# Shared expert of the last four tiles as four blocks of a seventeenth expert

**Profile.** How to read it: one execution, slowest core, us unless ns; L and a number is a source line. 1 busy time by engine, 2 the same in 40 slices (tenths; PEclk the granted TensorE clock), 3 DMA queues, 4 the chain that set the end, 5 groups by cost and what they waited for, 6 DMA issues and landing times.

```text
span 1086.7 us, 17583 instructions
## 1 busy us (share of the span) xinstructions
PE 1063.2 (98%) x5719; PEld 932.2 (86%) x5719; DVE 449.6 (41%) x980; ACT 378.4 (35%) x705; POOL 582.1 (54%) x577
## 2 busy tenths in 40 slices
PE   9999999999999999999999999999999999999993
PEld 7888888888888888788799999999999999999992
DVE  5356433436643435873433322333233333322225
ACT  4234332215332223422233333333333333333334
POOL 4020410013004005367788996989388994988763
PEclk9999999999999999999999999999999999999997
DMA  6200355540007797158875679666455664699988
GB/s 215 98 19 1 103 197 194 215 134 21 1 2 252 254 326 236 30 190 303 318 239 165 187 187 255 178 176 178 131 159 165 178 178 128 163 217 220 219 155 239
DMA packets 90722, 185.42 MB, mean 171 GB/s; under 512 B 12560, under 2 KB 40976, under 8 KB 89488
## 3 DMA queue, kind: packets, MB, share of 16 engines
q10 hardware_dynamic: 26944, 88.22, 24.0%
q1 hardware_dynamic: 46928, 58.06, 18.7%
q0 software_dynamic: 16768, 38.02, 15.7%
HBM read 136.03 MB, written 89.98 MB: 208 GB/s over the span
## 4 chain that ended last, share of the span: by engine, by line
PE 55%; DVE 3%; ACTq 0%; ACT 0%; issue 0%; POOL 0%; DVEq 0%
PE ps L1345 50%; PE ps L1696 3%; PE ps L1711 2%; DVE bst L1318 1%; DVE scratch L1250 0%; DVE crow L1163 0%; ACTq L782 0%; DVE small L1168 0%; DVE crow L1159 0%; ACT acc L937 0%; DVE crow L1174 0%; DVE bag L1321 0%; ACTq L79 0%; DVE R L955 0%; DVE crow L1179 0%
## 5 line engine op out<-in xcount | busy, mean ns | idle before, releaser
L1345 PE MATMUL ps<-R 128*128 (+2 forms) x4683 | 1002.2, 368 | 2.9 <-DVE R L955 2.8
L1345 PEld LDWEIGHTS ps<-R 128*128 128x128 f32 (+1 forms) x4683 | 815.8, 188 | 117.7 <-issue 7.5
L955 DVE TENSOR_TENSOR R<-ps,R 128x512 fp32r<-128x512 f32 (+1 forms) x282 | 181.9, 651 | 421.8 <-ACT R L878 257.6
L517 POOL TENSOR_TENSOR R<-raw,R 128x352 fp32r<-128x352 f32 (+2 forms) x165 | 171.4, 1039 | 12.9
L515 POOL TENSOR_TENSOR R<-raw,ones 128x352 fp32r<-128x352 f32 (+2 forms) x165 | 144.6, 877 | 55.5 <-PE ps L1345 36.4
L478 POOL TENSOR_TENSOR R<-raw,ones 128x512 fp32r<-128x512 f32 x27 | 29.2, 1081 | 264.5 <-PE ps L1345 214.0
L596 POOL DMA_INDIRECT acc<-expert_rows_dram,pos x64 | 99.5, 1555 | 19.9 <-issue 18.3
L611 ACT ACTIVATE R<-ps 128x512 fp32r<-128x512 f32 x124 | 70.3, 596 | 92.4 <-PE ps L1521 46.2
L859 ACT ACTIVATE R<-ps 128x512 fp32r<-128x512 f32 x79 | 47.3, 598 | 145.6 <-PE ps L1696 145.6
L888 ACT ACTIVATE scratch<-ps,small 128x512 f32<-128x512 f32 x79 | 54.4, 688 | 97.2 <-PE ps L1345 80.4
L562 POOL DMA_INDIRECT sorted_tokens_dram<-acc,pos x64 | 64.8, 1012 | 40.8 <-DVE pos L1210 21.9
(11 more groups left out here) (150 smaller groups left out, 499.2 us busy)
## 6 DMA issues: line engine op xcount, KB each, us to landing
raw<-in_L_ffn_w_routed_dram SPq DMA_DIRECT2D x128, 176.0 KB, 2.7
R<-sorted_tokens_dram ACTq DMA_DIRECT2D x79, 260.0 KB, 3.3
sorted_tokens_dram<-_attn_hidden_states_dram ACTq DMA_DIRECT2D x5, 4095.0 KB, 14.9
expert_rows_dram<-scratch ACTq DMA_DIRECT2D x79, 256.0 KB, 4.0
raw<-in_L_ffn_w_routed_dram SPq DMA_DIRECT2D x32, 256.0 KB, 3.3
acc<-_attn_hidden_states_dram SPq DMA_DIRECT2D x23, 256.0 KB, 4.5
raw<-in_L_attn_c_attn_w_dram SPq DMA_DIRECT2D x17, 256.0 KB, 6.0
acc<-shared_rows_dram POOLq DMA_DIRECT2D x16, 256.0 KB, 15.9
```

The source lines that it names most:

```text
L517: nc.gpsimd.tensor_tensor(lo, src, hi.bitcast(f32), ALU.subtract).then_inc(fw_lo, 1)
L955: nc.vector.tensor_tensor(dst, src, hi.bitcast(f32), ALU.subtract).then_inc(done, 1)
L1345: ins = nc.tensor.matmul(dst, lhs(a), rhs(b_), start=first and i == 0, stop=last and i == 2)
```

**Timings so far.**

| what | us |
|---|---|
| time, median of three runs (lowest to highest) | 1086.93 (1086.43 to 1087.89) |
| profiled execution: time, and its span | 1088.47, 1086.7 |
| TensorE busy | 1063.2 (98%) |
| GpSimd busy | 582.1 (54%) |
| VectorE busy | 449.6 (41%) |
| ScalarE busy | 378.4 (35%) |
| TensorE's last product ends, by the timeline | 1069.13 |

**Task.**

```python
x = layernorm(x + attention(x))          # x: (2, 1024, 512), fp32
scores = sigmoid(x @ gate_w.T) + gate_b  # 16 experts, top 4 of each token
shared = (silu(x @ w1s) * (x @ w3s)) @ w2s                # hidden size 352
routed = sum over the 4 experts e: p[e] * (silu((x @ w1[e]) * (x @ w3[e])) @ w2[e])
out = layernorm(x + shared + routed)
```

**Modification.** The shared expert of tiles 12 to 15 is no longer computed with the others. Only its first unit remains there, since the router's logits are in it. Those four tiles are stored to DRAM and come back as blocks 79 to 82, of an expert 16 whose weights are the shared ones; GpSimd splits them like those of any other expert. The result of a late block is added to its tile by VectorE. Statistics and norms of tiles 0 to 13 are placed between the late blocks. Some waits are merged or moved: the wait for the scatters that the early blocks need goes from block 2 to block 1.

```diff
+    NBS = NBLK - 1
+    SHD = SHC * NBS
+    EARLY_T = NBS * (SEQ // NBB) // P
+    LATE = TILES - EARLY_T
...
+    NBT = MAXB + LATE
...
+        NORM_GROUPS = [(0, 8), (8, 14), (14, 15), (15, 16)]
+        BY_POOL = [0, 1, 2, 3, 4, 8, 9, 10]
...
-            for e in range(1, NE):
+            for e in range(1, NE + 1):
                 if e == 1:
-                    pool.wait_ge(h_mm, SHU)
+                    pool.wait_ge(h_mm, SHD)
...
-                for t in range(TILES):
+                for t in list(range(EARLY_T, TILES)) + list(range(EARLY_T)):
...
-            shared_silu(3)
+            act.wait_ge(x1_ok, 2 * TB - TB // 2)
+            act.wait_ge(x1a_ok, TB // 2)
+            for j in range(LATE):
+                act.dma_start(x1_dram[j * P:(j + 1) * P, :], acc[:, EARLY_T + j, :]).then_inc(x1_st, 16)
...
             def load_block(b):
...
-                if b == 1:
-                    act.wait_ge(sc_st[1], 16 * TILES + 16)
-                elif b == 2:
+                elif b == 1:
 
                     for k, needed in enumerate(landed):
                         act.wait_ge(sc_st[k + 1], needed)
                         nc.scalar.activation(gate[:, k:k + 1], ones[:, :], ACT.Copy).then_inc(warm_ok, 1)
                 elif b == EARLY:
-                    for k in range(2, TOPK):
+                    for k in range(1, TOPK):
                         act.wait_ge(sc_st[k], 16 * TILES + 16)
...
+                    j = b - MAXB
+                    act.wait_ge(x1_st, 16 * LATE)
+                    act.dma_start(xrows[b % 4][:, 0:D], x1_dram[j * P:(j + 1) * P, :]).then_inc(xs_ld[b % 4], 16)
...
-                nc.scalar.activation(z[b % 2][:, 0:HID], bank(5 * (b % 2))[:, 0:HID], ACT.Copy).then_inc(z_cp, 1)
+                nc.scalar.activation(z[b % 2][:, 0:HID], bank(5 * (b % 2))[:, 0:HID], ACT.Copy if b < MAXB else ACT.Silu).then_inc(z_cp, 1)
...
+                if b == MAXB + 1:
+                    out_root(0)
+                elif b == MAXB + 2:
+                    out_norms(0, range(5, 8))
+                elif b == MAXB + 3:
+                    out_root(1)
+            out_norms(1, range(11, 14))
             out_root(2)
...
+            def late_add(j):
+
+                b, t = MAXB + j, EARLY_T + j
+                dve.wait_ge(blk_done, b + 2)
+                dve.wait_ge(g_ld[t], added(t))
+                nc.vector.tensor_tensor(acc[:, t, :], bank(4 + 3 * (b % 2)), acc[:, t, :], ALU.add).then_inc(late_ok, 1)
...
+            for b in range(NBT + 1):
+                if b > MAXB + 1:
+                    late_add(b - MAXB - 2)
+                if b:
+                    block_h_lo(b - 1)
+                if b < NBT:
+                    block_mul(b)
+                if b + 1 < NBT:
+                    block_x_lo(b + 1)
+                    if b + 1 < MAXB:
+                        block_weight(b + 1)
+
+                if b == MAXB:
+                    out_stats(0, 4)
+                elif b == MAXB + 1:
+                    out_stats(4, 8)
+                    out_variance(0)
+                elif b == MAXB + 2:
+                    out_factors(0)
+                    out_stats(8, 12)
+                elif b == MAXB + 3:
+                    out_stats(12, 14)
+                    out_variance(1)
...
-            hidden(4, ranks_at(3))
-            pe.wait_ge(h3_ok, 1)
-            third(3)
+            hidden(4)
             pe.wait_ge(fw_lo, 8)
-            pe.wait_ge(h1_cp, 5)
-            hidden(5)
+            pe.wait_ge(h1_cp, 3)
+            hidden(5, ranks_at(1))
...
-            hidden(10)
-            down(8)
-            hidden(11)
-            down(9)
-            down(10)
...
-            down(11)
+            down(SHD - 1)
...
-            for b in range(MAXB + 1):
+            for b in range(NBT + 1):
```

More of the change, by code:

```diff
@@ L44, in post_ln_attention_moe_kernel @@
     PAD = SHC * P - HSH
-    SHU = SHC * NBLK
+    NBS = NBLK - 1
+    SHD = SHC * NBS
+    EARLY_T = NBS * (SEQ // NBB) // P
+    LATE = TILES - EARLY_T
     assert NE <= PAD <= P
@@ L58, in post_ln_attention_moe_kernel @@
     INIT_COPIES = -(-MAXB * P // INIT_ROWS)
+    NBT = MAXB + LATE
+    assert HSH == HID
     EARLY = 8
@@ L75, in post_ln_attention_moe_kernel @@
     ys_dram = nc.dram_tensor("expert_rows_dram", (MAXB * P, D), f32, kind="Internal").ap()
+    x1_dram = nc.dram_tensor("late_tokens_dram", (LATE * P, D), f32, kind="Internal").ap()
     sh_dram = nc.dram_tensor("shared_rows_dram", (TILES * P, D), f32, kind="Internal").ap()
@@ L149, in post_ln_attention_moe_kernel @@
         SW2[SHC - 1] = view(35840, 2, D)
-        HB = [view(at, 2, BLK) for at in (34816, 24576)]
+        HB = [view(at, 2, BLK) for at in (24576, 34816)]
         W1_AT, W3_AT, W2_AT = 0, 2 * KD * HID, 4 * KD * HID
@@ L189, in post_ln_attention_moe_kernel @@
         z = [small[:, s, 0:HPAD] for s in range(2)]
-        STAGED = [0, 4, 5, 0, 1, 4, 5, 0, 0, 1, 2, 4, 0, 1, 2, 3]
+        STAGED = [3, 4, 5, 0, 1, 4, 5, 3, 0, 1, 2, 3]
         def staged(t):
@@ L259, in post_ln_attention_moe_kernel @@
         rt_step, iota_ok, m_ok, rk_mm, rk_rd = (sem(n) for n in ("rt_step", "iota_ok", "m_ok", "rk_mm", "rk_rd"))
-        pos_ok, tab_ok, zpad_ok = sem("pos_ok"), sem("tab_ok"), sem("zpad_ok")
-        xs_init, ys_init = sem("xs_init"), sem("ys_init")
+        pos_ok, tab_ok = sem("pos_ok"), sem("tab_ok")
+        rows_init, x1_st, late_ok = sem("rows_init"), sem("x1_st"), sem("late_ok")
         sc_st = [sem(f"sc_st{k}") for k in range(TOPK)]
@@ L360, in shared_rows, with added @@
             return (PAD, 0) if c == 0 else (0, c * P - PAD)
-        UNITS = [(nb, 0) for nb in range(NBLK)] + [(nb, c) for nb in range(NBLK) for c in range(1, SHC)]
+        UNITS = [(nb, 0) for nb in range(NBLK)] + [(nb, c) for nb in range(NBS) for c in range(1, SHC)]
         assert SHC == 3
-        UNIT_BANKS = [(0, 2), (1, 4), (3, 5), (6, 2), (0, 1)] + [((3, 0), (1, 2))[u % 2 == 0] for u in range(5, SHU)]
-        H_ORDER = [0, 1, 2, 4, 3] + list(range(5, SHU))
+        UNIT_BANKS = [(0, 2), (1, 4), (3, 5), (6, 2), (0, 1)] + [((3, 0), (1, 2))[u % 2 == 0] for u in range(5, len(UNITS))]
+        H_ORDER = [u for u in range(len(UNITS)) if u != NBS]
+        assert len(H_ORDER) == SHD
+        def added(t):
+            return 16 * (TOPK + (t < EARLY_T))
         def down_unit(d):
             return UNITS.index(divmod(d, SHC))
-        E0_AT = {2: [0], 3: [1], 4: [2], 5: [3], 6: [4], 7: [5], 8: [6, 7], 9: [8], 10: [9, 10]}
-        NORM_GROUPS = [(0, 6), (6, 11), (11, 16)]
-        BY_POOL = [3, 4, 5, 9, 10, 13]
+        E0_AT = {2: [0], 3: [1, 2], 4: [3, 4], 5: [5, 6], 6: [7, 8], 7: [9, 10]}
+        NORM_GROUPS = [(0, 8), (8, 14), (14, 15), (15, 16)]
+        BY_POOL = [0, 1, 2, 3, 4, 8, 9, 10]
         block = ctx.enter_context(nc.Block())
@@ L443, in _ @@
                 sp.dma_start(raw[r:P, 2, :], w2_shared[h:h + P - r, :]).then_inc(wraw_ld[2], 16)
-            for e in range(NE):
+            for e in range(NE + 1):
                 for i in range(PIECES):
@@ L450, in _ @@
                         kind, k = divmod(i, KD)
-                        rows = (w1_routed, w3_routed)[kind][e, k * P:(k + 1) * P, :]
+                        src = (w1_routed, w3_routed)[kind][e] if e < NE else (w1_shared, w3_shared)[kind]
+                        rows = src[k * P:(k + 1) * P, :]
                         sp.dma_start(raw[:, n % 3, 0:HID], rows).then_inc(wraw_ld[n % 3], 16)
@@ L455, in _ @@
                         m = LAST_ROWS if k == HC - 1 else P
-                        sp.dma_start(raw[0:m, n % 3, :], w2_routed[e, k * P:k * P + m, :]).then_inc(wraw_ld[n % 3], 16)
-            for t in (0, 1, 3, 2, 4, 5, 6, 7, 9, 8, 10, 11, 12, 13, 14, 15):
+                        src = w2_routed[e] if e < NE else w2_shared
+                        sp.dma_start(raw[0:m, n % 3, :], src[k * P:k * P + m, :]).then_inc(wraw_ld[n % 3], 16)
+            for t in (0, 5, 1, 6, 2, 7, 3, 4, 8, 11, 9, 12, 10, 13, 14, 15):
                 before = sum(p < t for p in BY_POOL)
@@ L553, in _ @@
                 pool.wait_ge(sc_st[k], 16)
-            pool.wait_ge(xs_init, 16 * INIT_COPIES)
+            pool.wait_ge(rows_init, 16 * (INIT_COPIES + TOPK + 1))
             pool.wait_ge(x1_ok, TB + TB // 2)
@@ L564, in _ @@
             pool.wait_ge(tab_ok, 1)
-            for e in range(1, NE):
+            for e in range(1, NE + 1):
                 if e == 1:
-                    pool.wait_ge(h_mm, SHU)
+                    pool.wait_ge(h_mm, SHD)
                     pool.wait_ge(fw_lo, SHP + PIECES)
                 elif e < NWS:
-                    pool.wait_ge(o_mm, SHU)
+                    pool.wait_ge(o_mm, SHD)
                 else:
@@ L580, in _ @@
                         pool.wait_ge(sc_st[k], 16 * TILES + 16)
-                    for t in range(TILES):
+                    for t in range(EARLY_T):
```

(143 more changed lines are left out.)

**After the run.** Slower: a run takes 0.72% more time than it did.

The changed kernel took 1095.28 us (median of 4 runs, 1093.95 to 1095.80) against 1086.95 us before (median of four runs here): ratio 1.0072, 95% interval 1.0060 to 1.0085, so it is slower by 0.7%.

What follows compares the result with a forecast made beforehand. The prediction took TensorE to bound the kernel through the shared expert and routed blocks. Its sum was 1086.9 - 8 + 26.8 - 9.9 + 2 = about 1098 us; predicted 1097.5 us, range 1092 to 1103.

Steps and rivals of the forecast that it cites:

- Work removed, 21.9 us: In the shared expert, ahead of the routed blocks: 96 matmuls of 512 columns taken out at 0.228 us each, 21.9 us.
- The prediction's bracket: Count of matmuls taken from the shared expert: 24 for hidden units plus the third product, 36 for down products.
- GpSimd does not come earlier, so the blocks gain at most about 10 us: Ahead of the ninth block's load: scatters run to 550.9 us regardless, so blocks come at most about 10 us earlier.
- The prediction's rows: Profile rows before the change: scatters run to 550.9 us, ninth block's load at 562.4, fourth block's down product at 566.75.
- Expert 1's weights: Third weights split at 565.75 us, first used at 571.1 if expert 0 has five blocks: 5.4 us left.
- Four blocks at 6.69 us: Added to the routed blocks: four more blocks at 6.69 us each cost 26.8 us.
- Stalls of about 2 us among the late blocks: Between the late blocks: statistics, roots and table loads stall them by some 2 us more.
- End of the program 9.9 us shorter: Behind the last product: 17.6 us shrink to about 7.7 us as most output norms move earlier, so 9.9 us won.
- the three sizes (8, 2 and 9.9 us): Terms of the sum: 8 us lead taken of the 21.9, 2 us late-block stalls, 9.9 us won at the end.
- The other side that the prediction named: Router and scatters end earlier too, all 21.9 us count, time about 1082 us; faster was given 0.07.

**Why the prediction was right.**

The prediction was 1097.5 us with a range of 1092 to 1103, slower at 0.89. The measured time is 1095.28 us, against 1086.95 us before. The main cause of the outcome: the four added blocks cost 26.8 us, and the 21.9 us of TensorE work taken out ahead of the blocks could pay for them only in part, since ScalarE's wait for GpSimd's last scatter, ahead of the load of the ninth block, stops TensorE. With that wait alone (for the last two of the four rounds of scatters) moved behind the next eight blocks, the kernel took 1080.94 us, 0.7% under the kernel before; with it in place the change is 0.7% over it.

- **Work removed, 21.9 us (96 matmuls at 0.228 us): right.** The blocks started 22.8 us earlier, at 507.84 us instead of 530.62. (The prediction's bracket adds up to 96 only with two hidden units of 24 matmuls, 12 of the third product and 36 of the down products.)
- **GpSimd does not come earlier, so the blocks gain at most about 10 us: right in mechanism.** The last scatter started at 547.91 us instead of 549.93, and at 549.79 and 550.37 us in two variants of the changed kernel. TensorE stood still for 12.2 us, the products behind the gap took 2.8 us longer at a granted clock of 0.57, and of a lead of 25.1 us just ahead of the gap 9.9 us were left. That 9.9 meets "about 10" so closely is luck. The prediction's rows leave 562.4 - 550.9 = 11.5 us, and it doesn't show the step from there to 10; it had no slower products; and in the run with the norms put behind the late blocks, in which the wait is the same, 7.6 us were left. What held in both executions is that the ninth block's load went out 2.9 us behind the start of the last scatter (550.79 against 547.91 us, 553.24 against 550.37).
- **Expert 1's weights, which GpSimd splits behind the scatters, as a second limit of 5.4 us: wrong.** It held only if expert 0 had five blocks, and it has eight. With the wait moved, the weights were ready 3.2 us ahead of their first use, at 565.0 us against 568.2, even with a lead of over 20 us. This bound, taken half into account, made the lead 8 us in the sum, which lies between the 9.9 and the 7.6 us measured.
- **Four blocks at 6.69 us: right.** The last product ended 17.7 us later, which is 26.8 - 9.9 + 0.9, and late blocks that nothing stalls follow each other at 6.69 us (1068.95 to 1075.64 us with the norms put behind).
- **Stalls of about 2 us among the late blocks: too large.** They came to 0.9 us. With the norms put behind the last block the stall was gone and the kernel took 1107.76 us, 11.1 us more by the ratios to the kernel before.
- **End of the program 9.9 us shorter: too small.** It is 17.6 - 6.2 = 11.4 us; the tail behind the last block took 6.2 us, not 7.7, a figure for which the prediction gives no row.

In the traces shown the three sizes (8, 2 and 9.9 us) err by 1.9, 1.1 and 1.5 us, all to the slow side, 4.5 us in sum; the first of them is within what two executions differ by. The two profiled executions differ by 6.4 us and the medians by 8.3 us: the profiled run of the kernel before was itself 1.5 us above its median (1088.47 against 1086.95 us). So the balance of the traces is good to about 2 us, and no finer. The other side that the prediction named, about 1082 us if the whole lead counted, came true only with the wait moved (1080.94 us), and not because the scatters came earlier.

The order of the waits explains why a load that nobody needed yet could stop TensorE. The Trainium skill, page "PSUM — Partial Sum Buffer", section "Engine vs sequencer instructions", says that the queues of ScalarE, VectorE and GpSimd are strictly first in, first out. The trace agrees: the fifth block's first product was finished at 539.2 us, but ScalarE's copy of it ran at 552.44 us, behind the load that waited for the scatter.

**What to carry to other kernels.**

Before work is taken from the front of the critical engine, look for the other queues that run beside it at a pace of their own: what they must finish becomes the new limit, and the lead is worth only what lies between it and them. A wait holds up everything behind it in its engine's program; ask of each one which data the next piece really needs, and put the rest of the wait as late as it may stand. Work of the idle engines at the end of the program is cheap under the last pieces of the critical one: here 11 us were saved for about 1 us of stalls.

**What the runs showed of the hardware.**

The gap cost more than its length, since TensorE's clock fell with it. The views of stretches (bounds: length, busy time of the engines, granted clock, DMA share, GB/s) of the changed kernel, for the products behind the gap:

```profile
554.11:561.13 7.02, 7.02 (x23) 6.13 (x24) 0.93 (x4) 1.19 (x2) 6.71 (x10) 0.57 0.64 192
```

The granted clock was 0.57, near the lower of the two levels (1.2 of 2.4 GHz), and the products took 2.8 us longer than at full clock. The Trainium skill, page "TensorE: Matmul & The Clock Gate", section "HAM oscillation — how this bites in real kernels", describes this fall of the clock after waits; the trace agrees, with 0.57 behind a wait of 12.2 us.

More surprising was a short gap. Ahead of the second block's first product TensorE waited 1.79 us both in the changed kernel and in the run with ScalarE's wait moved behind eight more blocks. The stretch behind it in the run with the wait moved:

```profile
517.47:521.20 3.73, 3.73 (x14) 3.66 (x15) 0.00 (x0) 0.00 (x0) 2.82 (x4) 0.54 0.99 381
```

and in the changed kernel:

```profile
516.92:519.10 2.18, 2.18 (x14) 2.16 (x15) 0.00 (x0) 0.00 (x0) 1.57 (x3) 1.00 0.96 363
```

The same gap was followed by a clock of 0.54 in one execution and of 1.00 in the other, and the 12 products took 3.73 us and 2.19 us. In a third execution, with the norms put behind the late blocks, the gap was 1.79 us again, and the clock behind it 1.00. So a gap of this length may or may not cost 1.5 us more than itself; what decides it, these runs don't show.
